# GpSimd, not ScalarE, makes the bf16 copies of queries and keys from the third batch on

## The chip, the cores and the metric

The kernel runs on the 8 cores of one Trainium2 chip. Each core has five engines with instruction queues of their own: TensorE (PE in the rows; its weight loads are PEld), VectorE (DVE), ScalarE (ACT), GpSimd (POOL) and SyncE (SP, which here only issues transfers). Every core runs the same program on its own share of the tokens of the second layer; the first layer, where the change lies, is computed on every core for all 8 batches. The metric is device time in microseconds of the slowest core. The profiled execution shown is that of core 1, the slowest of its run.

## The reference

Three layers, one behind the other, on x of shape (8, 128, 32, 32). The change touches the first only:

```python
x = (input - mean) * scale + shift                       # a batch norm
qkv = jnp.einsum('oc,bchw->bohw', pw_w, x)               # 1x1 convolution, 4 heads of 32 channels
q, k, v = jnp.split(qkv.reshape(b, 4, 96, h, w), 3, axis=2)
attn = jnp.einsum('bnchw,bncyx->bnhwyx', q, k) / np.sqrt(32)
attn = jax.nn.softmax(attn, axis=-1)                     # over x alone, in each row y
out = jnp.einsum('bnhwyx,bncyx->bnchw', attn, v)
out = einsum('oc,bchw->bohw', out_w, out) + out_b + input
# then: causal attention with 64 heads of 2 channels, and a mixture of 8 experts
```

So for each batch, queries, keys and values of 1024 tokens are projected, all 1024 x 1024 scores of 4 heads are formed, and the softmax runs over the 32 keys of one image row.

## The kernel before, in words

The first layer fills the stretch from 20 to 700 us. Its work is cut into 128 *pairs* t: 8 batches of 16 pairs, each pair 2 blocks of 128 keys by a step of 256 queries by 4 heads. Every engine walks over t in one loop and does for each t a fixed list of things that belong to different pairs, since each step of the work runs some pairs ahead of or behind another:

- PE, in this order: `raw(t + 8, 0)`, a rough product of bf16 queries and keys for the first half of the keys (L1072, called *first* here); in every fourth pair the spreading of the reciprocals (L1165); the exact scores of pair t in fp32 (L1097, with a bf16 guard subtracted, L1101); `raw(t + 8, 1)`, the rough product of the second half (L1072 again, *second*); in three pairs of four the sums (L1116); in six pairs of a batch a piece of the projection of the next batch (q and k at L1050, v at L1047, *prep*); and the weighting of the values for pair t - 7 (L1135).
- ACT: copies first out of PSUM as bf16 (L857), now and then the spread reciprocals (L863), takes exp of the scores in two halves (L883 twice), and then empties the prep (L829 and L830 for q and k, L821 for v).
- DVE: the maximum of second and of the copied first (L1495), a tree of maxima in bf16 (L1450, L1455), two multiplications of exp by reciprocals (L1439), and in every fourth pair a reciprocal (L1486).
- POOL has nothing to do between the set-up and the end of the first layer.

The maxima guide the guard, so the rough products of a batch begin 8 pairs ahead of it: first for batch b starts in the *local* pair 8 of batch b - 1. The preps of batch b lie in the local pairs 3 (queries, first half), 4 (queries, second half), 5 (keys, first half), 7 (keys, second half), 8 and 11 (values) of batch b - 1; I call the first four q0, q1, k0 and k1. So k1 is the last thing that first of the next batch needs, and it stands one pair ahead of it. Batches 0 and 1 are prepared otherwise (batch 1 by DVE, L1465 and L1466).

PSUM: first, second, each half of the scores, each spread and each prep take a double bank in turn out of three, in the order of the list `items`. An item on PE waits until the item three places ahead of it has been read (`pair_free`). For a prep that is when its fp32 copy is done (`prep_read`). Each prep of q and k is read twice out of PSUM by ACT: once to bf16 (`qh`, `kh`, for the rough product), once to fp32 (`qf`, `kf`, for the scores):

```python
act.activation(*prep_to(j, bf16=True), ACT.Identity, bias=bias).then_inc(b_half_act, 1)   # L829
act.activation(*prep_to(j), ACT.Identity, bias=bias).then_inc(b_prep_act, 1)              # L830
```

The two forms of the keys are laid out differently in a row of SBUF: in `kf` an image row's 32 keys are dealt out so that neighbours of one key row (index y) stand 4 fp32 words apart, in `kh` they stand side by side. The order of the work on each engine is that of the loop over t and of the table `PREPARED`; semaphores carry the rest.

Of the kernel before, what the change touches and what calls it, by code (L numbers as in the profile page):

```python
# [9 lines left out]
ACT = mybir.ActivationFunctionType  # L10
# [6 lines left out]
H = W = 32  # L17
T = H * W
HALF = T // 2
NT = T // P  # L20
# [23 lines left out]
STEPS = T // QS  # L44
SUB = NT // 2
# [15 lines left out]
PREPS = [(0,) + k for k in KINDS] + [PREPARED[t] for t in sorted(PREPARED)]  # L61
BY_VECTOR = [j for j, (b, kind, _) in enumerate(PREPS) if (b, kind) == (0, "k") or b == 1]
BY_SCALAR = [j for j in range(len(PREPS)) if j not in BY_VECTOR]
CENTRED_FROM = NPAIR - 6


# [43 lines left out]
def centres(t):  # L110

    h = t - CENTRED_FROM
    return h if 0 <= h < 2 * DRAINED else None
# [161 lines left out]
def hybrid_kernel(nc, a, out):  # L275
# [7 lines left out]
    with ExitStack() as ctx:  # L283
# [3 lines left out]
        def sem(name):  # L287
            return ctx.enter_context(nc.semaphore(name))
# [54 lines left out]
        def half(ap, th):  # L343
            return ap[:, th * HALF:(th + 1) * HALF]
# [9 lines left out]
        qf, kf = [[cut([T]) for _ in range(2)] for _ in range(2)]  # L354
        qh, kh = [[cut([T], BF16) for _ in range(2)] for _ in range(2)]
# [67 lines left out]
        def cv(c, n=1):  # L423
            return CV[:, c:c + n]
# [8 lines left out]
        def wt(what):  # L433
# [14 lines left out]

        b_prep, b_prep_act, b_prep_dve = [sem(n) for n in (
            "b_projected", "b_projected_copied_by_scalar", "b_projected_copied_by_vector")]  # L450
        b_half_act, b_half_dve = sem("b_bf16_made_by_scalar"), sem("b_bf16_made_by_vector")
        b_first, b_seen, b_second, b_both, b_level = [sem(n) for n in (
            "b_first_half_raw", "b_first_half_copied", "b_second_half_raw", "b_both_halves_compared", "b_max_levels")]
        b_max, b_moved, b_guard = [sem(n) for n in ("b_max", "b_max_turned", "b_guard")]
# [40 lines left out]
        def wait(eng, s, v):  # L495
            if v > 0:
                eng.wait_ge(s, v)

        def keys_of(ap):

            return ap.rearrange("p (c k) -> p k c", k=NT)
# [3 lines left out]
        def pair(kind, n):  # L505

            return bank(2 * (items.index((kind, n)) % 3), 2)

        def prep_read(eng, j):

            if j in BY_VECTOR:
                eng.wait_ge(b_prep_dve, BY_VECTOR.index(j) + 1)
            else:
                eng.wait_ge(b_prep_act, BY_SCALAR.index(j) + 1)

        def bf16_made(eng, b):

            for these, s in ((BY_SCALAR, b_half_act), (BY_VECTOR, b_half_dve)):
                n = [j for j in these if PREPS[j][1] != "v" and PREPS[j][0] <= b]
                if n:  # L520
                    eng.wait_ge(s, len(n))

        def prep_to(j, bf16=False):

            b, kind, th = PREPS[j]
            o = pair("prep", j)[:, 0:HALF]
            if kind == "k":
                y = slice(th * (H // 2), (th + 1) * (H // 2))
                if bf16:
                    return (kh[b % 2].rearrange("p (k a y) -> p k a y", k=NT, y=H)[:, :, :, y],  # L530
                            o.rearrange("p (y a k) -> p k a y", k=NT, a=W // NT))
                c = slice(th * (P // 2), (th + 1) * (P // 2))
                return kf[b % 2].rearrange("p (k c) -> p k c", k=NT)[:, :, c], keys_of(o)
            return half({"q": qh if bf16 else qf, "v": V0}[kind][b % 2], th), o

        def pair_free(pe, kind, n):

            i = items.index((kind, n)) - 3
            if i < 0:
                return  # L540
            kind, n = items[i]
            if kind == "centred":
                CA.after(pe, (f"xc{n % 2}", n // 2))
            elif kind == "prep":
                prep_read(pe, n)
            else:
                read = {"first": b_seen, "second": b_both, "scores": b_exp, "spread": b_spr}[kind]
                pe.wait_ge(read, n + 1)
# [139 lines left out]
        def _(pool):  # L688
# [22 lines left out]
            for n in range(NH0):  # L711

                v = spread[H * n:H * (n + 1), n, :].rearrange("p (y a) -> p y a", y=H)
# [4 lines left out]
            v = minus_same[:, :].rearrange("p (y a) -> p y a", y=H)  # L718
# [14 lines left out]
                CG.after(pool, (name, 0))  # L733


            pool.wait_ge(b_pv, NPAIR)
            pool.memset(V1.rearrange("p b n (s c) -> p (b n s) c", c=VS)[:, :, VS - 1:VS], 1.0).then_inc(d_set, 1)  # L737
            for i in range(TURNS):
                it, last, old, oldest = turn(i)
                if CLEARED <= i < CLEARED + 4:  # L740
# [4 lines left out]
                    n = B * T // 4  # L745
# [7 lines left out]
                if old not in (None, OWN_K, LAST):  # L753
                    to, n = (planes_q, nq) if old == OWN_Q else (planes[PLANE[old]], nk[old % 2])
# [38 lines left out]
        def _(act):  # L793
# [19 lines left out]
            def prepared(j):  # L813

                b, kind, _ = PREPS[j]
                act.wait_ge(b_prep, j + 1)
                if kind == "v":

                    if b >= 2:
                        act.wait_ge(b_pv, (b - 1) * STEPS * SUB)  # L820
                    act.activation(*prep_to(j), ACT.Copy).then_inc(b_prep_act, 1)  # L821
                    return
                if b >= 2:
                    act.wait_ge(b_qk, 2 * (b - 1) * STEPS * SUB)
                    act.wait_ge(b_second, (b - 1) * STEPS * SUB)
                if j == 0:
                    act.wait_ge(biases_copied, 1)
                bias = cv(c_bq if kind == "q" else c_bk)
                act.activation(*prep_to(j, bf16=True), ACT.Identity, bias=bias).then_inc(b_half_act, 1)  # L829
                act.activation(*prep_to(j), ACT.Identity, bias=bias).then_inc(b_prep_act, 1)  # L830

            for j in range(len(KINDS)):
                if j in BY_SCALAR:
                    prepared(j)
# [11 lines left out]
            for t in range(START, END):  # L846
# [18 lines left out]
                if g is not None:  # L865
                    b, q = g // STEPS, g % STEPS
# [3 lines left out]
                if g is not None:  # L870
                    b, q = g // STEPS, g % STEPS
# [6 lines left out]
                if 0 <= t < NPAIR:  # L878
                    wait(act, b_pv, t + 1 - RING)
                    slots = E0[:, 2 * t % (2 * RING):2 * t % (2 * RING) + 2, :].rearrange("p s (n q) -> p n s q", n=NH0)  # L880
                    for duo in range(2):
# [3 lines left out]
                                       ACT.Exp, scale=SCALE0).then_inc(b_exp, 1)  # L885
                if t in PREPARED and PREPS.index(PREPARED[t]) in BY_SCALAR:
                    prepared(PREPS.index(PREPARED[t]))
# [39 lines left out]
            def parts_of(it):  # L927
                return (planes_q, nq) if it == OWN_Q else (planes[PLANE[it]], nk[it % 2])

            for i in range(TURNS):  # L930
# [19 lines left out]
                if it is not None and it < B:  # L950
                    CP.after(act, ("va", it))
                    if it >= 2:
# [3 lines left out]
                                           bias=eps_c[:, 0:1]), ("dsd", it))  # L956
# [8 lines left out]
                if oldest not in (None, OWN_K, LAST):  # L965
                    to, n = parts_of(oldest)
# [5 lines left out]
                if old not in (None, OWN_K, LAST):  # L972
                    to, n = parts_of(old)
# [780 lines left out]
```

## Time and profile before

| what | us |
|---|---|
| median of the 3 runs shown | 1186.79 (1183.09 to 1188.0) |
| the profiled execution, its own time | 1182.67 |
| its span, core 1 (from first to last instruction) | 1180.9 |
| spans of the 8 cores | 1174.6 to 1180.9 |
| the first layer in it | 20 to 700 |

The device time of the profiled execution is its longest span and 1.8 us around it. It lies 4.1 us below the median of the three runs, so differences are worked out on the profiled execution and then put on the median.

### The profile page before, as it was taken

What the parts mean: (1) busy time and instruction counts of PE and PEld (TensorE: products, weight loads), DVE (VectorE), ACT (ScalarE), POOL (GpSimd) and SP (SyncE); (2) the same over time, 40 slices, a digit from 0 to 9 for tenths busy, and PEclk for the clock granted to TensorE, in tenths of its full rate; (3) what the DMA queues carried; (4) which work ended last, traced back from release to release, by engine and by line L of the source; (5) the groups of instructions that cost most, each with busy time, mean ns of one, the idle gap of its engine ahead of it and who ended that gap; (6) DMA issues with size and microseconds to landing.
All of it is one profiled execution on the core that took longest, in us unless ns stands there. A gap on an engine that the chain in (4) does not pass through costs nothing.

```text
span 1180.9 us, 28059 instructions; the slowest of 8 cores (1174.6 to 1180.9 us)
## 1 busy us (share of the span) xinstructions
PE 1054.3 (89%) x11923; PEld 511.5 (43%) x11923; DVE 868.1 (74%) x1406; ACT 832.5 (70%) x915; POOL 109.1 (9%) x137
## 2 busy tenths in 40 slices
PE   6788999898998999998989999783988989999798
PEld 3254455455454454554544434561322323323343
DVE  3569989989889898899898675999534545547724
ACT  4456777776777777777776536466978989989372
POOL 3000000000000000000000000666000203031200
PEclk8589999999999999999998999796989999989998
DMA  5000000000000000000000000256432213122000
GB/s 162 1 2 2 2 2 2 2 2 2 2 2 2 2 2 2 2 2 1 2 2 2 1 1 1 67 183 226 140 97 66 73 44 91 50 74 55 5 1 19
DMA packets 39784, 41.15 MB, mean 35 GB/s; under 512 B 15254, under 2 KB 34004, under 8 KB 39660
## 3 DMA queue, kind: packets, MB, share of 16 engines
q1 hardware_dynamic: 37600, 38.44, 11.0%
q8 instruction: 95, 1.56, 0.5%
q0 software_dynamic: 2048, 0.91, 0.4%
q14 instruction: 29, 0.24, 0.1%
q10 hardware_dynamic: 12, 0.00, 0.0%
HBM read 22.02 MB, written 17.29 MB: 33 GB/s over the span
## 4 chain that ended last, share of the span: by engine, by line
PE 51%; ACT 17%; DVE 14%; issue 10%; SPq 5%; DMA 2%; POOL 0%; ACTq 0%; DVEq 0%; POOLq 0%
ACT arena L918 10%; PE ps L1097 9%; PE ps L1135 7%; PE ps L1116 7%; DVE arena L1439 6%; PE ps L1072 4%; PE ps L1050 3%; SPq L607 3%; PE ps L1047 3%; ACT arena L883 3%; PE ps L1290 3%; PE ps L1270 2%; ACT arena L857 2%; PE ps L1165 2%; PE ps L1101 2%
## 5 line engine op out<-in xcount | busy, mean ns | idle before, releaser
L1439 DVE TENSOR_TENSOR arena<-arena 128x1024 f32<-128x1024 f32 x256 | 301.4, 1212 | 6.8 <-ACT arena L863 6.6
L883 ACT ACTIVATE arena<-ps 128x1024 f32<-128x1024 f32 x256 | 249.0, 1029 | 49.5 <-PE ps L1101 47.4
L918 ACT ACTIVATE arena<-ps 128x1536 f32<-128x1536 f32 x192 | 260.5, 1586 | 26.7 <-PE ps L1270 20.3
L1604 DVE TENSOR_TENSOR arena<-arena,mask 128x128 f32<-128x128 f32 x512 | 117.6, 292 | 129.7 <-ACT arena L918 129.7
L1495 DVE TENSOR_TENSOR arena<-ps,arena 128x1024 bf16<-128x1024 f32 x128 | 156.5, 1222 | 75.6 <-PE ps L1072 73.6
L857 ACT ACTIVATE arena<-ps 128x1024 bf16<-128x1024 f32 x128 | 131.0, 1024 | 105.6 <-PE ps L1072 104.1
L1097 PE MATMUL ps<-arena 32*128 32x256 f32 x2048 | 174.9, 412 | 11.2 <-DVE arena L1466 4.5
L1290 PE MATMUL ps<-arena 128*9 128x512 f32 (+7 forms) x2048 | 167.0, 425 | 6.6 <-DVE arena L1604 6.6
L1135 PE MATMUL ps<-arena 128*32 128x256 f32 x2048 | 139.5, 384 | 27.3 <-DVE arena L1439 26.2
L1116 PE MATMUL ps<-arena,same 128*32 128x256 f32 x2048 | 132.5, 388 | 0.0
L1097 PEld LDWEIGHTS ps<-arena 32*128 32x128 f32 x2048 | 98.0, 194 | 45.2 <-issue 39.3
L1270 PE MATMUL ps<-Yall,arena 51*128 51x512 bf16 (+7 forms) x768 | 92.3, 301 | 25.9 <-ACT arena L918 14.3
L1072 PE MATMUL ps<-arena 32*128 32x512 bf16 x512 | 104.7, 406 | 6.3 <-DVE arena L1495 4.2
L1135 PEld LDWEIGHTS ps<-arena 128*32 128x32 f32 x2048 | 57.9, 109 | 94.1 <-DVE arena L1439 36.3
L1270 PEld LDWEIGHTS ps<-Yall,arena 51*128 51x128 bf16 x768 | 37.1, 96 | 126.2 <-ACT arena L918 61.4
L1101 PE MATMUL ps<-arena,minus_same 32*128 32x256 bf16 x1024 | 89.2, 276 | 0.0
L1450 DVE TENSOR_TENSOR arena<-arena 128x1024 bf16<-128x1024 bf16 (+2 forms) x192 | 88.4, 461 | 0.2
L1116 PEld LDWEIGHTS ps<-arena,same 128*32 128x32 f32 x2048 | 57.3, 111 | 56.8 <-issue 30.0
L737 POOL MEMSET arena<- 128x1024 f32 x1 | 1.9, 1936 | 685.9 <-PE ps L1135 685.9
L1486 DVE RECIPROCAL arena<-ps 128x256 f32<-128x256 f32 x32 | 56.0, 1751 | 9.5 <-PE ps L1116 9.5
L1072 PEld LDWEIGHTS ps<-arena 32*128 32x128 bf16 x512 | 25.3, 93 | 84.8 <-issue 33.8
L1290 PEld LDWEIGHTS ps<-arena 128*9 128x9 f32 x2048 | 37.9, 90 | 52.4 <-DVE arena L1604 31.3
(211 smaller groups left out, 1069.1 us busy)
## 6 DMA issues: line engine op xcount, KB each, us to landing
arena<-kst SPq DMA_DIRECT2D x128, 96.0 KB, 2.3
kst<-arena SPq DMA_DIRECT2D x8, 768.0 KB, 3.9
X<-in_x SPq DMA_DIRECT2D x8, 512.0 KB, 10.2
kst<-arena SPq DMA_DIRECT2D x8, 512.0 KB, 5.0
attn<-arena SPq DMA_DIRECT2D x120, 18.0 KB
kst<-arena SPq DMA_DIRECT2D x8, 256.0 KB, 5.1
qst<-arena SPq DMA_DIRECT2D x12, 128.0 KB, 2.6
Yall<-qst SPq DMA_DIRECT2D x48, 24.0 KB
```

The costliest lines, as they stand in the source:

```text
L857: act.activation(seen[u // 2 % 3][:, 2 * (u % 2):2 * (u % 2) + 2, :].rearrange("p n k -> p (n k)"), pair("first", u), ACT.Copy).then_inc(b ...
L883: act.activation(slots[:, 2 * duo:2 * duo + 2], pair("scores", 2 * t + duo).rearrange("p (n s q) -> p n s q", n=2, s=2), ACT.Exp, scale=SC ...
L918: act.activation(ring[:, u % 4, c * BPC * HALF:(c + 1) * BPC * HALF], bank(BPC * (f % 2), BPC), ACT.Exp).then_inc(d_exp, 1)
L1072: mm = pe.matmul(half(o, n), qh[b % 2][rows, at:at + P], half(kh[b % 2][rows], half_of_keys), start=True, stop=True)
L1097: pe.matmul(o, kf[b % 2][rows, key:key + P], qf[b % 2][rows, at:at + QS], start=True, stop=False)
L1116: mm = pe.matmul(bank(7)[H * n:H * (n + 1), 0:QS], same[:, :], e[:, n * QS:(n + 1) * QS], start=p == 0 and s == 0, stop=p == SUB - 1 and s ...
L1135: mm = pe.matmul(bank(6)[D0 * n:D0 * (n + 1), 0:QS], V0[b % 2][:, v:v + D0], e[:, n * QS:(n + 1) * QS], start=p == 0 and s == 0, stop=p == ...
L1270: mm = pe.matmul(o, Kt[u % 4][row:row + QP, j * P:(j + 1) * P], Qt[q % 3][row:row + QP, b, :, OWN_T * j:OWN], start=True, stop=True)
L1290: mm = pe.matmul(o, V1[:, b, j, VS * (4 * s + g):VS * (4 * s + g + 1)], ring[:, (2 * p + g // 2) % 4, at:at + n], start=j == 0, stop=j == ...
L1439: dve.tensor_tensor(e, e, spread_r[g % 2], ALU.mult).then_inc(b_norm, 1)
L1495: dve.tensor_tensor(v, pair("second", u), v, ALU.max).then_inc(b_both, 1)
L1604: dve.tensor_tensor(v, v, m, ALU.min).then_inc(d_mask, 1)
```

## The change

For batches 2 to 7 (24 preps: 4 of each batch) ACT makes only the fp32 copy, now as the first thing behind the prep's matmul. POOL then reads that fp32 copy in SBUF and writes the bf16 copy. PE's first product of a batch waits for POOL's copies in place of ACT's. ACT's wait for the rough products two batches back moves to POOL, and ACT waits instead until POOL has read what it overwrites, two batches back. Nothing else moves.

```diff
+BY_GPSIMD = [j for j, (b, kind, _) in enumerate(PREPS) if b >= 2 and kind != "v"]
...
         def bf16_made(eng, b):
 
-            for these, s in ((BY_SCALAR, b_half_act), (BY_VECTOR, b_half_dve)):
-                n = [j for j in these if PREPS[j][1] != "v" and PREPS[j][0] <= b]
+            for these, s in ((BY_SCALAR, b_half_act), (BY_VECTOR, b_half_dve), (BY_GPSIMD, b_half_pool)):
+                n = [j for j in these if PREPS[j][1] != "v" and PREPS[j][0] <= b
+                     and (these is BY_GPSIMD or j not in BY_GPSIMD)]
...
+        def bf16_from(j):
+
+            b, kind, th = PREPS[j]
+            if kind == "q":
+                return half(qh[b % 2], th), half(qf[b % 2], th)
+            y = slice(th * (H // 2), (th + 1) * (H // 2))
+            return (kh[b % 2].rearrange("p (k a y) -> p k a y", k=NT, y=H)[:, :, :, y],
+                    kf[b % 2].rearrange("p (k y a) -> p k a y", k=NT, y=H)[:, :, :, y])
...
+            for j in BY_GPSIMD:
+                b = PREPS[j][0]
+                prep_read(pool, j)
+                pool.wait_ge(b_second, (b - 1) * STEPS * SUB)
+                pool.tensor_copy(*bf16_from(j)).then_inc(b_half_pool, 1)
...
                 if b >= 2:
                     act.wait_ge(b_qk, 2 * (b - 1) * STEPS * SUB)
-                    act.wait_ge(b_second, (b - 1) * STEPS * SUB)
+                    wait(act, b_half_pool, sum(PREPS[i][0] <= b - 2 for i in BY_GPSIMD))
...
-                act.activation(*prep_to(j, bf16=True), ACT.Identity, bias=bias).then_inc(b_half_act, 1)
+                if j not in BY_GPSIMD:
+                    act.activation(*prep_to(j, bf16=True), ACT.Identity, bias=bias).then_inc(b_half_act, 1)
                 act.activation(*prep_to(j), ACT.Identity, bias=bias).then_inc(b_prep_act, 1)
```

ScalarE before, from q0 to behind k0 of a batch (`ps` is PSUM, `arena` the SBUF that holds all buffers of this layer; L829 is the bf16 copy, L830 the fp32 copy):

```order
L829 ACTIVATE arena<-ps,CV 128x512
L830 ACTIVATE arena<-ps,CV 128x512
L857 ACTIVATE arena<-ps 128x1024
L883 ACTIVATE arena<-ps 128x2x2x256 x2
L829 ACTIVATE arena<-ps,CV 128x512
L830 ACTIVATE arena<-ps,CV 128x512
L857 ACTIVATE arena<-ps 128x1024
L883 ACTIVATE arena<-ps 128x2x2x256 x2
L829 ACTIVATE arena<-ps,CV 128x32x16
L830 ACTIVATE arena<-ps,CV 128x8x64
L857 ACTIVATE arena<-ps 128x1024
L863 ACTIVATE arena<-ps 128x1024
```

The same place in the changed kernel, where lines have new numbers (L849 is the fp32 copy, L876 the copy of first, L902 exp, L882 the spread):

```order
L849 ACTIVATE arena<-ps,CV 128x512
L876 ACTIVATE arena<-ps 128x1024
L902 ACTIVATE arena<-ps 128x2x2x256 x2
L849 ACTIVATE arena<-ps,CV 128x512
L876 ACTIVATE arena<-ps 128x1024
L902 ACTIVATE arena<-ps 128x2x2x256 x2
L849 ACTIVATE arena<-ps,CV 128x8x64
L876 ACTIVATE arena<-ps 128x1024
L882 ACTIVATE arena<-ps 128x1024
```

The bf16 copy ahead of each fp32 copy is gone, and the rest of ScalarE's list is as it was.

TensorE before, from the end of local pair 7 to the first scores of local pair 8 (L1135 the weighting, L1072 first, L1097 the scores; in brackets the semaphores waited for):

```order
L1135 MATMUL ps<-arena 32x256 [waits b_normalized]
L1135 MATMUL ps<-arena 32x256 x3
L1072 MATMUL ps<-arena 128x512 [waits b_bf16_made_by_vector,b_bf16_made_by_scalar,b_exp]
L1072 MATMUL ps<-arena 128x512
L1097 MATMUL ps<-arena 128x256 [waits b_projected_copied_by_scalar,b_both_halves_compared,b_guard]
```

And in the changed kernel (L1154 the weighting, L1091 first, L1116 the scores):

```order
L1154 MATMUL ps<-arena 32x256 [waits b_normalized]
L1154 MATMUL ps<-arena 32x256 x3
L1091 MATMUL ps<-arena 128x512 [waits b_bf16_made_by_vector,b_bf16_made_by_gpsimd,b_bf16_made_by_scalar,b_exp]
L1091 MATMUL ps<-arena 128x512
L1116 MATMUL ps<-arena 128x256 [waits b_projected_copied_by_scalar,b_both_halves_compared,b_guard]
```

No matmul moved; first has one wait more, on POOL's copies, and the scores, second and all later matmuls stand behind it.

## Rows read from the trace of the kernel before

**Rows 1.** Busy times from 20 to 700 us: PE, PEld, DVE, ACT, POOL, clock, DMA.
```profile
20.00:700.00 680.00, 625.07 (x8150) 335.39 (x8149) 578.88 (x692) 470.68 (x551) 2.02 (x1) 0.95 0.01 2
```

**Rows 2.** Waits of PE from 25 to 690 us: total, times, longest.
```profile
PE ps L1135 <- DVE arena L1439: 25.4, 17, 1.7
PE ps L1050 <- ACT arena L883: 7.0, 8, 0.9
```

**Rows 3.** ACT's fp32 copies, group by shape, 25 to 690 us: count, busy, mean ns, idle before.
```profile
L830 ACT ACTIVATE arena<-ps,CV 128x512 f32<-128x512 f32 x24 | 16.3, 680 | 0.0
```

**Rows 4.** Timeline, q0 to k0 of batch 3: start, length, engine, line.
```profile
225.46 0.39 PE L1072 MATMUL ps<-arena 32*128 32x512 bf16 x2
227.13 0.41 PE L1072 MATMUL ps<-arena 32*128 32x512 bf16 x2
...
229.66 0.69 ACT L829 ACTIVATE arena<-ps,CV 128x512 bf16<-128x512 f32 x1 [0.30 <-PE ps L1050]
230.25 0.68 ACT L830 ACTIVATE arena<-ps,CV 128x512 f32<-128x512 f32 x1
230.56 0.39 PE L1072 MATMUL ps<-arena 32*128 32x512 bf16 x2
230.99 1.02 ACT L857 ACTIVATE arena<-ps 128x1024 bf16<-128x1024 f32 x1
231.07 0.71 PE L1097 MATMUL ps<-arena 32*128 32x256 f32 x8
232.27 0.38 PE L1072 MATMUL ps<-arena 32*128 32x512 bf16 x2
232.52 1.02 ACT L883 ACTIVATE arena<-ps 128x1024 f32<-128x1024 f32 x1 [0.51 <-PE ps L1101]
233.59 0.70 PE L1050 MATMUL ps<-X,WT 128*128 128x512 f32 x1 [0.94 <-ACT arena L883]
```

**Rows 5.** Timeline of a pair whose scores wait for no prep.
```profile
252.87 0.39 PE L1072 MATMUL ps<-arena 32*128 32x512 bf16 x2
...
254.36 1.02 ACT L883 ACTIVATE arena<-ps 128x1024 f32<-128x1024 f32 x1
254.38 0.39 PE L1072 MATMUL ps<-arena 32*128 32x512 bf16 x2
```

**Rows 6.** Timeline around k1 of batch 3.
```profile
245.84 0.69 ACT L829 ACTIVATE arena<-ps,CV 128x512 bf16<-128x512 f32 x1 [0.29 <-PE ps L1050]
246.05 1.22 DVE L1439 TENSOR_TENSOR arena<-arena 128x1024 f32<-128x1024 f32 x1
246.73 0.39 PE L1072 MATMUL ps<-arena 32*128 32x512 bf16 x2
247.18 0.69 DVE L1450 TENSOR_TENSOR arena<-arena 128x1024 bf16<-128x1024 bf16 x1
248.41 0.41 PE L1072 MATMUL ps<-arena 32*128 32x512 bf16 x2
```

**Rows 7.** DVE's timeline: its idle time ahead of the maximum behind q0 and k0.
```profile
227.58 1.23 DVE L1495 TENSOR_TENSOR arena<-ps,arena 128x1024 bf16<-128x1024 f32 x1 [0.99 <-PE ps L1072]
238.86 1.23 DVE L1495 TENSOR_TENSOR arena<-ps,arena 128x1024 bf16<-128x1024 f32 x1 [1.51 <-PE ps L1072]
```

**Rows 8.** POOL's groups by shape: busy, mean ns, idle before.
```profile
L765 POOL CAST arena<-arena 128x512 bf16<-128x512 f32 x1 | 0.6, 609 | 0.6 <-DVE arena L1569 0.6
L729 POOL COPY Xo<-X 128x1024 f32<-128x1024 f32 x1 | 2.0, 2017 | 10.8 <-DMA X<-in_x 10.8
```

**Rows 9.** One DVE line where POOL works beside it: ns minimum, median, maximum.
```profile
L1544 DVE SCALAR_TENSOR_TENSOR arena<-arena,qkw x18: 739/752/1643, 738.9 to 813.5; 128x512 f32<-128x512 f32 x18
```

**Rows 10.** Timeline: POOL and DVE in turn, second layer.
```profile
778.44 1.15 POOL L761 TENSOR_TENSOR arena<-arena 128x512 f32<-128x512 f32 x1
779.28 0.85 DVE L1544 SCALAR_TENSOR_TENSOR arena<-arena,qkw 128x512 f32<-128x512 f32 x1
779.55 1.60 POOL L761 TENSOR_TENSOR arena<-arena 128x512 f32<-128x512 f32 x1
```

More of the change, by code:

```diff
@@ L450, in hybrid_kernel @@
             "b_projected", "b_projected_copied_by_scalar", "b_projected_copied_by_vector")]
-        b_half_act, b_half_dve = sem("b_bf16_made_by_scalar"), sem("b_bf16_made_by_vector")
+        b_half_act, b_half_dve, b_half_pool = [sem(f"b_bf16_made_by_{n}") for n in ("scalar", "vector", "gpsimd")]
         b_first, b_seen, b_second, b_both, b_level = [sem(n) for n in (
```

## The prediction

> **What bounds the kernel now.** I read the busy times of the stretch first, because the change lies in one layer: from 20 to 700 us PE is busy 625.1 of 680 us, DVE 578.9, ACT 470.7, POOL 2.0 [rows 1]. So PE is nearest to its limit, DVE next, ACT has 209 us to spare and POOL is empty. Then PE's waits, since a kernel so close to PE's limit moves only by what PE does or waits for: 25.4 us for DVE's multiplications, in 17 pieces, and 7.0 us for ACT's exp ahead of a prep [rows 2]. Nothing there waits for ACT's bf16 copies. Then the instructions that the change is about: L830 (fp32) runs 24 times at 680 ns with no idle time ahead of it, straight behind its twin L829 (bf16) [rows 3]. Last the timeline at the preps. The six batches run alike there, so I read batch 3 and multiply by 6.
>
> **What it removes: 24 bf16 copies on ACT.** From L829's start at 245.84 [rows 6] the fp32 copy would come first and end 0.68 later; today it ends some 0.59 later than that, since L830 starts 230.25 - 229.66 behind L829 [rows 4]. Who waits for the fp32 copy? It frees the double bank of the prep, and the scores of the next pair stand three items behind. At q1 L830 ends at 230.25 + 0.68 = 230.93, and the scores start at 231.07, although first was issued at 230.56 [rows 4]. So a semaphore of this kind takes about 0.14 us to act, which I use for every hand-over below. In a pair whose scores wait for no prep, second follows first by 254.38 - 252.87 = 1.51 us and exp starts 1.49 after first [rows 5]. At q1 these are 232.27 - 230.56 = 1.71 and 232.52 - 230.56 = 1.96; at q0 second follows after 227.13 - 225.46 = 1.67 [rows 4]. With the bank free 0.59 earlier, both q pairs should fall to the undisturbed pattern. At q0 that is worth 0.16. At q1 PE idles 0.94 ahead of the prep k0 at 233.59, which waits for exp (232.52 + 1.02) [rows 4], so there the whole 0.47 of exp counts. At k0 the next pair holds a spread and its scores wait for the copy of first, which ACT starts as soon as first is there: nothing gained. Per batch 0.16 + 0.47 = 0.63 us, if all of it is kept; 0.33 if only second's 0.16 and (0.20 less rounding) 0.17 is. What hides the rest of ACT's relief is that the copy of first starts at 230.99, 0.04 after first ends at 230.95 [rows 4]: ACT was waiting for PE anyway.
>
> **What it adds: a hop for k1.** Today first of the next batch is issued at 246.73, when the weighting is out of the way; L829's bf16 has been ready since 245.84 + 0.69 = 246.53 [rows 6]. So the old copy is hidden with 0.2 us to spare. Now the fp32 copy ends at 245.84 + 0.68 = 246.52, POOL gets the word at 246.66, copies, and PE gets the word 0.14 later. Two sizes are open.
>
> *The copy itself (c).* POOL's cast of 512 contiguous fp32 values took 0.609 us, its gather of 1024 values that lie 8 words apart 2.017 us [rows 8]. The queries are contiguous; the keys are read 4 words apart. The row nearest to the keys is the gather, half of it: c = 1.01 us. Bounds: 0.61 (the stride is free) and 1.15, POOL's two-input instruction over 512 values [rows 10]. The Trainium skill (GPSIMD Engine Reference, Performance pitfalls for Q7 kernels) says that reads whose step exceeds 8 bytes take about 2.9 cycles an element in place of 1.9; at its 1.2 GHz that is an estimate of 1.24 us for the keys, and the sum below would be 1.4 us larger by it. The gather's row, 1.97 ns an element, agrees in kind and is somewhat cheaper.
>
> *The port (w).* In the second layer DVE's L1544 takes 0.75 us alone and up to 1.64 beside POOL [rows 9]. The order can be read: POOL's instruction at 779.55 took 1.60 in place of 1.15, so it stood 0.45 until 780.00, when DVE's one of 779.28 was nearly done (its row ends at 780.13) [rows 10]. An instruction of one engine thus waits for the one running on the other, and a waiting POOL gets its turn between two of DVE. At k1 DVE runs L1439 from 246.05 to 247.27, with L1450 straight behind at 247.18 [rows 6]; both read two SBUF operands, as L1544 does. POOL asks at 246.66 and gets its turn, as there, 0.13 ahead of the end, at 247.14: w = 0.48. Bounds: 0, or one DVE instruction more, 0.48 + 0.69 = 1.17.
>
> The Trainium skill (SBUF — State Buffer, Practical consequences) speaks against this change here: a VectorE instruction with two SBUF inputs contends with a GpSimd one that reads SBUF, and the later one is blocked for the whole length of the other. The rows agree: 1.60 against 1.15. By the rule w is 0.48; were the ports free it would be 0 and the sum 2.9 us smaller.
>
> So first goes out at 246.66 + 0.48 + 1.01 + 0.14 = 248.29 in place of 246.73: PE stands 1.56 us. Of that 0.17 comes back, as second follows after 1.51 in place of 248.41 - 246.73 = 1.68. Net 1.39. PE runs its list in order, so the scores, second and the weighting behind first all go 1.39 later, DVE's next maximum waits for that second, and nothing behind gives it back: from there PE and DVE wait for each other in turn.
>
> **What else moves.** DVE is held while POOL copies: 0.6 us at q0, about 1.0 at k0, 1.0 at k1; at q1 it runs a reciprocal with PSUM as its one input, which I count at nothing. It has 0.99 us of idle time behind q0 and 1.51 behind k0 [rows 7], 1.04 there once PE comes 0.47 earlier; at k1 it waits for the late second. So all is hidden, at k0 barely; uncovered it would be 2.6 us a batch. The new wait on ACT (POOL's copies two batches back) was met some 80 us before. POOL's queue has nothing behind the copies until the layer ends.
>
> **Sum.** 6 x (1.39 - 0.63) = 6 x 0.76 = +4.6 us. The profiled execution would go from 1182.67 to 1187.3; on the median, 4.1 us above it, from 1186.79 to 1191.4, that is 0.4% slower. About 0.5% (5.9 us) is what a measurement of this kernel can tell from no change, so this is a loss just inside it.
>
> **Rivals.**
> *Slower: POOL loses the port.* If DVE's queued instruction goes first, w = 1.17, and k1 costs 1.56 + 0.69 - 0.17 = 2.08: 6 x (2.08 - 0.63) = +8.7, 1195.5. With c = 1.15 and gains of 0.33 it is 6 x (2.22 - 0.33) = +11.3, 1198.1. It decides from w + c above 1.71 us (5.9 / 6 + 0.63 + 0.17, less the two hand-overs' 0.07 past 246.73). For it: DVE starts L1450 at 247.18, before L1439's row ends, so there may be no gap [rows 6]. Against it: POOL got its turn between two such DVE instructions before [rows 10].
> *Slower: DVE becomes the bound.* If the idle time at q0, k0 and k1 did not cover DVE's 2.6 us a batch, up to 15.6 us come on top: 1207 at most. Against it are the gaps [rows 7]; it decides where k0's 1.04 is too short.
> *Same: the hop is cheap.* No port wait and a copy at 0.61: first at 246.66 + 0.61 + 0.14 = 247.41, 0.68 later, net 0.51: 6 x (0.51 - 0.63) = -0.7, 1186.1. Against it: the gather's price [rows 8].
> *Faster: ACT's time is on the path.* If all 24 x 0.59 = 14.2 us counted, less 6 x 1.39 = 8.3, the change would win 5.9: 1180.9, and more if the hop is cheap. For it: PE waits for exp [rows 2]. Against it: that wait is 7.0 us in all, at L1050.
>
> **How the numbers follow.** Forecast (port shared in turn, c near 1) 0.52, of which 0.12 above +0.5%; POOL loses the port 0.20; DVE the bound 0.05; cheap hop 0.18; ACT on the path 0.05. Faster 0.05; same 0.40 + 0.18 = 0.58; slower 0.12 + 0.20 + 0.05 = 0.37. The predicted time is 1191.4. The range goes from the cheap hop's 1186.1 less 1.9 for the spread of the runs, 1184.2, to 1198.1, the port lost with the dear copy; outside are the faster case, DVE as the bound and some of the runs' own spread.
>
> **What would show it.** The bf16 copy of q near 0.6 and of k near 1.0 us on POOL; of the k1 copies each lengthened by about 0.5 and DVE's L1450 behind it by about 1.0; PE idle some 1.5 us, 6 times, ahead of first, released by POOL; second 1.5 after first at q0 and q1, and PE's wait ahead of k0 halved. Wrong would be: no such wait on PE, a longer one, or DVE's maxima late in pairs in which they waited for PE.

## The result, and the profile after

The changed kernel takes 1191.76 us, the kernel before 1184.99 in the same comparison (medians of 6 runs each; 1188.45 to 1195.94 and 1182.27 to 1188.0). The ratio is 1.0059, with a 95% interval of 1.0033 to 1.0086: 6.8 us slower, where +4.6 was forecast. Medians and ratios, here and below, are of fast executions alone, since in some executions of these kernels, the kernel before among them, the cores of one die or both show a lower clock and take some per cent longer. The profiled execution took 1191.73 us; its slowest core is core 5, with a span of 1190.0. POOL's loop (L748 to L752) and some lines ahead of it are new, so the lines named before have other numbers: the copy that POOL makes is L752, ACT's fp32 copy L849, first and second L1091, the prep L1069, the weighting L1154, the spread L1184, exp L902, and on DVE the multiplications L1458, the tree L1469, the maximum L1514, the reciprocal L1505.

Busy times first, core 5, from 20 to 700 us (PE, PEld, DVE, ACT, POOL, then the clock), to be held against [rows 1]:

```profile
20.00:700.00 680.00, 618.41 (x8080) 335.23 (x8078) 587.74 (x690) 454.19 (x524) 31.77 (x25) 0.95 0.01 2
```

POOL's 29.7 us of copies are there, ACT has lost 16.5, and DVE has grown by 8.9 although it does the same work: it is held. Next PE's waits from 25 to 690 us (in all, times, longest), to be held against [rows 2]:

```profile
PE ps L1154 <- DVE arena L1458: 25.4, 17, 1.7
PE ps L1091 <- POOL arena L752: 9.3, 6, 1.5
PE ps L1069 <- ACT arena L902: 5.4, 8, 0.7
```

The first row is unchanged to the tenth. The second is the forecast new wait, 6 times 1.54 us ahead of first. The third fell from 7.0 to 5.4. Now the timeline of core 5 from q0 to k1 of batch 3 (start, length, engine, line, idle time before), which answers to [rows 4 to 7]:

```profile
230.92 2.35 DVE L1458 TENSOR_TENSOR arena<-arena 128x1024 f32<-128x1024 f32 x2
...
232.59 1.15 POOL L752 CAST arena<-arena 128x512 bf16<-128x512 f32 x1 [61.51 <-ACT arena L849]
...
233.19 1.10 DVE L1469 TENSOR_TENSOR arena<-arena 128x1024 bf16<-128x1024 bf16 x1
...
237.28 1.75 DVE L1505 RECIPROCAL arena<-ps 128x256 f32<-128x256 f32 x1
237.48 0.61 POOL L752 CAST arena<-arena 128x512 bf16<-128x512 f32 x1 [3.74 <-ACT arena L849]
...
237.62 0.39 PE L1091 MATMUL ps<-arena 32*128 32x512 bf16 x2
...
239.13 0.39 PE L1091 MATMUL ps<-arena 32*128 32x512 bf16 x2
...
240.19 0.70 PE L1069 MATMUL ps<-X,WT 128*128 128x512 f32 x1 [0.67 <-ACT arena L902]
...
242.11 1.57 POOL L752 CAST arena<-arena 128x512 bf16<-128x512 f32 x1 [4.01 <-ACT arena L849]
...
242.63 2.13 DVE L1458 TENSOR_TENSOR arena<-arena 128x1024 f32<-128x1024 f32 x1
244.69 0.68 DVE L1469 TENSOR_TENSOR arena<-arena 128x1024 bf16<-128x1024 bf16 x1
245.45 1.23 DVE L1514 TENSOR_TENSOR arena<-ps,arena 128x1024 bf16<-128x1024 f32 x1
...
251.50 2.35 DVE L1458 TENSOR_TENSOR arena<-arena 128x1024 f32<-128x1024 f32 x2
252.43 0.69 ACT L849 ACTIVATE arena<-ps,CV 128x512 f32<-128x512 f32 x1 [0.30 <-PE ps L1069]
253.18 1.61 POOL L752 CAST arena<-arena 128x512 bf16<-128x512 f32 x1 [9.50 <-ACT arena L849]
253.77 1.57 DVE L1469 TENSOR_TENSOR arena<-arena 128x1024 bf16<-128x1024 bf16 x1
...
254.94 0.39 PE L1091 MATMUL ps<-arena 32*128 32x512 bf16 x2 [1.54 <-POOL arena L752]
...
256.44 0.39 PE L1091 MATMUL ps<-arena 32*128 32x512 bf16 x2
...
256.87 1.23 DVE L1514 TENSOR_TENSOR arena<-ps,arena 128x1024 bf16<-128x1024 f32 x1 [1.53 <-PE ps L1091]
```

Read it in three places. **The gain:** at q1 second follows first after 239.13 - 237.62 = 1.51 us (1.71 before), and PE idles 0.67 ahead of k0's prep (0.94 before); from q1's first to that prep it is 240.19 - 237.62 = 2.57 us, where it was 233.59 - 230.56 = 3.03 [rows 4]. **The loss:** at k1 the fp32 copy ends at 252.43 + 0.69 = 253.12, POOL's copy at 253.18 + 1.61 = 254.79, and first goes out at 254.94 after PE has stood 1.54 us. **The port:** q0 and q1 are the same copy of the same shape, and take 1.15 and 0.61. At q0 DVE runs multiplications with two SBUF operands (until 233.27), at q1 a reciprocal that reads PSUM. At k1 POOL asks at 253.18 while DVE's last multiplication runs to about 253.8 (its row, of two, ends at 251.50 + 2.35 = 253.85), then copies until 254.79, and DVE's L1469 behind it takes 1.57 in place of 0.69.

The Trainium skill (SBUF — State Buffer, Who interferes with whom, Practical consequences) says that a VectorE instruction with two SBUF inputs contends with a GpSimd one that reads SBUF, that one with at most one SBUF input (outside the modes that use both ports) does not, and that the order of issue decides which of the two is blocked. The trace agrees: 1.15 us beside the multiplications, 0.61 beside the reciprocal.

**Where the rest went.** The batches of the first layer can be timed one by one, from the start of q0's copy to that of the next batch. Three of them on core 5 of the changed kernel (length, busy times of PE, PEld, DVE, ACT, POOL, clock):

```profile
148.88:232.59 83.71, 77.14 (x1028) 41.95 (x1024) 74.24 (x85) 57.14 (x66) 4.96 (x4) 0.96 0.01 2
232.59:313.07 80.48, 74.04 (x1028) 40.83 (x1024) 74.14 (x85) 57.14 (x66) 4.95 (x4) 1.00 0.01 2
313.07:396.50 83.43, 77.13 (x1028) 41.93 (x1024) 74.24 (x85) 57.14 (x66) 4.95 (x4) 0.96 0.01 2
```

and three on core 1 of the kernel before:

```profile
224.56:305.73 81.17, 75.85 (x1028) 41.34 (x1031) 72.03 (x85) 59.45 (x70) 0.00 (x0) 0.98 0.01 2
305.73:385.51 79.78, 74.31 (x1028) 40.85 (x1031) 71.95 (x85) 59.46 (x71) 0.00 (x0) 1.00 0.01 2
385.51:466.70 81.19, 75.87 (x1028) 41.62 (x1030) 72.03 (x85) 59.44 (x71) 0.00 (x0) 0.98 0.01 2
```

A batch at full clock takes 79.77 before and 80.48 after: 0.71 us more, 4.3 for six. The other batches differ in the granted clock alone: 1.4 us longer at 0.98, about 3 at 0.96. Over the eight cores, five batches each, the time above the shortest batch comes to 5.4 us a core before and 7.9 after. 4.3 + 2.5 = 6.8, the measured difference of the medians. That it meets to the tenth is luck: the 2.5 comes from one profile of each kernel, the device time is that of the slowest core alone, and in e10 the same two kernels lie 9.4 us apart. In the two profiled executions it is core 1's 4.2 against core 5's 9.1: 4.3 + 4.9 = 9.2, where 1191.73 - 1182.67 = 9.1.

When the clock falls is seen in slices of 2 us on core 5 (same columns) and on PE's row ahead of them:

```profile
218.00:220.00 2.00, 1.86 (x14) 0.88 (x16) 2.00 (x5) 0.60 (x1) 0.00 (x0) 0.65 0.00 0
220.00:222.00 2.00, 2.00 (x16) 1.19 (x16) 2.00 (x3) 1.01 (x2) 0.00 (x0) 0.50 0.00 0
222.00:224.00 2.00, 2.00 (x26) 0.94 (x18) 0.42 (x1) 0.54 (x2) 0.00 (x0) 0.50 0.00 0
224.00:226.00 2.00, 2.00 (x26) 0.95 (x28) 1.73 (x3) 1.84 (x2) 0.00 (x0) 0.65 0.00 0
```

```profile
171.23 0.39 PE L1091 MATMUL ps<-arena 32*128 32x512 bf16 x2 [1.54 <-POOL arena L752]
...
199.95 0.64 PE L1154 MATMUL ps<-arena 128*32 128x256 f32 x8 [1.27 <-DVE arena L1458]
...
218.13 0.69 PE L1154 MATMUL ps<-arena 128*32 128x256 f32 x8 [1.65 <-DVE arena L1458]
...
301.57 0.64 PE L1154 MATMUL ps<-arena 128*32 128x256 f32 x8 [1.65 <-DVE arena L1458]
```

0.50 is the level of 1.2 GHz. The fall comes right behind the 1.65 us that PE idles for DVE in local pair 1 (218.13), and none follows the 1.54 us at k1. The wait alone doesn't settle it: the same 1.65 us comes in the next batch (301.57), and that batch runs at full clock from end to end. PE idles as long in pairs 13 and 1 of the kernel before (1.27 and 1.65 at 275.39 and 293.58 on its core 1), and its clock falls there too, for 3.4 us (0.80, 0.50 and 0.84 in the three slices from 294 to 300) where it is nearly 7 here.

Counted in the two profiles, over the same 8 x 5 batches: the clock falls 27 times before and 31 times after. Of the 40 waits of 1.65 us it follows 24 before and 28 after, of the 40 of 1.27 us three in each, and of the 40 at k1 none. So there are hardly more falls; there are more long ones, 11 of nearly 7 us where the kernel before has 3, and the rest are half as long.

### The profile page after: what moved, and what is told of

The parts are those of the page before. It is cut to its first block, busy times and chain, and to the rows that moved or that the text cites. A ratio compares the mean times of both kernels' runs of the same rounds, so it can differ in the third digit from the quotient of the medians.

```text
span 1190.0 us, 28095 instructions; the slowest of 8 cores (1178.7 to 1190.0 us)
## 1 busy us (share of the span) xinstructions
PE 1055.9 (89%) x11923; PEld 514.1 (43%) x11923; DVE 881.4 (74%) x1406; ACT 818.5 (69%) x891; POOL 139.5 (12%) x161
## 3 DMA queue, kind: packets, MB, share of 16 engines
q8 instruction: 95, 1.56, 0.5%
## 4 chain that ended last, share of the span: by engine, by line
issue 39%; PE 27%; ACT 13%; DVE 9%; SPq 6%; POOL 3%; DMA 2%; POOLq 0%; ACTq 0%; DVEq 0%
ACT arena L937 10%; SPq L619 4%; PE ps L1116 4%; PE ps L1135 3%; DVE arena L1458 3%; POOL arena L752 2%; PE ps L1154 2%; PE ps L1309 2%; PE ps L1289 2%; PE ps L1069 1%; PE ps L1402 1%; PE ps L1369 1%; PE ps L1091 1%; PE ps L1066 1%; PE ps L1373 1%
## 5 line engine op out<-in xcount | busy, mean ns | idle before, releaser
L1458 DVE TENSOR_TENSOR arena<-arena 128x1024 f32<-128x1024 f32 x256 | 306.8, 1232 | 6.8 <-ACT arena L882 6.6
L902 ACT ACTIVATE arena<-ps 128x1024 f32<-128x1024 f32 x256 | 249.0, 1029 | 42.5 <-PE ps L1120 38.7
L876 ACT ACTIVATE arena<-ps 128x1024 bf16<-128x1024 f32 x128 | 130.9, 1024 | 130.7 <-PE ps L1091 130.7
L1514 DVE TENSOR_TENSOR arena<-ps,arena 128x1024 bf16<-128x1024 f32 x128 | 156.4, 1222 | 68.8 <-PE ps L1091 66.3
L1116 PE MATMUL ps<-arena 32*128 32x256 f32 x2048 | 176.1, 410 | 9.0 <-DVE arena L1485 4.5
L1154 PE MATMUL ps<-arena 128*32 128x256 f32 x2048 | 139.4, 384 | 27.3 <-DVE arena L1458 26.2
L1135 PE MATMUL ps<-arena,same 128*32 128x256 f32 x2048 | 133.3, 390 | 0.0
L1091 PE MATMUL ps<-arena 32*128 32x512 bf16 x512 | 104.4, 406 | 16.6 <-POOL arena L752 9.3
L1116 PEld LDWEIGHTS ps<-arena 32*128 32x128 f32 x2048 | 99.7, 194 | 37.8 <-issue 32.6
L1154 PEld LDWEIGHTS ps<-arena 128*32 128x32 f32 x2048 | 57.8, 109 | 94.1 <-DVE arena L1458 36.3
L1469 DVE TENSOR_TENSOR arena<-arena 128x1024 bf16<-128x1024 bf16 (+2 forms) x192 | 96.0, 500 | 0.2
L752 POOL CAST arena<-arena 128x512 bf16<-128x512 f32 x24 | 29.7, 1238 | 529.7 <-ACT arena L849 529.7
L1135 PEld LDWEIGHTS ps<-arena,same 128*32 128x32 f32 x2048 | 57.6, 111 | 56.4 <-issue 29.9
L1091 PEld LDWEIGHTS ps<-arena 32*128 32x128 bf16 x512 | 25.0, 93 | 100.2 <-issue 43.2
L1505 DVE RECIPROCAL arena<-ps 128x256 f32<-128x256 f32 x32 | 56.0, 1750 | 9.5 <-PE ps L1135 9.5
```

Source lines behind the costliest of these rows:

```text
L876: act.activation(seen[u // 2 % 3][:, 2 * (u % 2):2 * (u % 2) + 2, :].rearrange("p n k -> p (n k)"), pair("first", u), ACT.Copy).then_inc(b ...
L902: act.activation(slots[:, 2 * duo:2 * duo + 2], pair("scores", 2 * t + duo).rearrange("p (n s q) -> p n s q", n=2, s=2), ACT.Exp, scale=SC ...
L1091: mm = pe.matmul(half(o, n), qh[b % 2][rows, at:at + P], half(kh[b % 2][rows], half_of_keys), start=True, stop=True)
L1116: pe.matmul(o, kf[b % 2][rows, key:key + P], qf[b % 2][rows, at:at + QS], start=True, stop=False)
L1135: mm = pe.matmul(bank(7)[H * n:H * (n + 1), 0:QS], same[:, :], e[:, n * QS:(n + 1) * QS], start=p == 0 and s == 0, stop=p == SUB - 1 and s ...
L1154: mm = pe.matmul(bank(6)[D0 * n:D0 * (n + 1), 0:QS], V0[b % 2][:, v:v + D0], e[:, n * QS:(n + 1) * QS], start=p == 0 and s == 0, stop=p == ...
```

## The experiments

The table sums up what is used below. *Shortest batch* is the least of the 40 batch periods of a profile (8 cores, 5 each), that is one at full clock; *lowered* counts the batches over 0.3 us above it; *excess* is the mean over cores of the time above it in five batches. The ratio is to the kernel before, run beside it. The excess comes from one profile each and is coarser than the rest. Six times the difference of the shortest batches and the difference of the excess, added up, meet the difference of the mean spans of the cores within 1.5 us in each of the ten runs; the device time, that of the slowest core, scatters more (e1, e2 and e10 by 2 to 3 us).

| kernel | shortest batch, us | lowered, of 40 | excess, us | ratio (95%) |
|---|---|---|---|---|
| before | 79.77 | 24 | 5.4 | |
| changed | 80.48 | 30 | 7.9 | 1.0059 (1.0033 to 1.0086) |
| e1_k1_stays_on_act | 79.08 | 18 | 3.6 | 0.9963 (0.9949 to 0.9978) |
| e2_only_k1_on_gpsimd | 81.16 | 24 | 4.7 | 1.0080 (1.0052 to 1.0108) |
| e3_keys_read_side_by_side | 80.02 | 25 | 6.3 | 1.0018 (0.9999 to 1.0036) |
| e4_k1_one_pair_earlier | 78.73 | 21 | 4.1 | 0.9929 (0.9911 to 0.9948) |
| e5_matmuls_in_the_wait | 80.79 | 30 | 7.7 | 1.0071 (1.0051 to 1.0092) |
| e6_before_k1_earlier | 79.41 | 18 | 3.2 | 0.9961 (0.9943 to 0.9979) |
| e7_before_preps_in_0_to_3 | 79.03 | 12 | 2.2 | 0.9937 (0.9916 to 0.9958) |
| e8_gpsimd_preps_in_0_to_3 | 78.39 | 2 | 0.7 | 0.9888 (0.9865 to 0.9912) |
| e9_matmuls_in_waits_for_dve | 80.47 | 1 | 0.5 | 1.0003 (0.9984 to 1.0023) |
| e10_changed_kernel_again | 80.48 | 30 | 8.1 | 1.0089 (1.0066 to 1.0112) |

### e1: k1's copy goes back to ACT

```diff
-BY_GPSIMD = [... if b >= 2 and kind != "v"]
+BY_GPSIMD = [... if b >= 2 and (kind == "q" or (kind, th) == ("k", 0))]
...
+                    if j not in BY_GPSIMD:
+                        act.wait_ge(b_second, (b - 1) * STEPS * SUB)
```

> GpSimd makes only q0, q1 and k0; ScalarE makes k1 both ways as before. Theory (the loss is the hop ahead of first, the gain is the double bank that comes free earlier behind q0 and q1): PE's 9.3 us of waits for GpSimd are gone and the 0.46 and 0.16 us a batch stay, 6 x 0.63 = 3.8 us less than before, ratio to before 0.997; each batch 79.2 us at the full clock (before 79.8, after 80.5). Rival (what costs is VectorE held by GpSimd's reads, 0.5 us at q0 and 0.9 at k0): no faster than before, ratio 1.000 to 1.005, a batch 79.8 or more.

1179.10 us against 1182.93. The shortest batch is 79.77 - 79.08 = 0.69 us below the kernel before. PE's waits (25 to 690 us, core 7) hold none for POOL, and the one for exp stays at the changed kernel's value:

```profile
PE ps L1156 <- DVE arena L1460: 25.4, 17, 1.7
PE ps L1071 <- ACT arena L904: 5.4, 8, 0.7
```

So the gain is real and comes from the three other copies: 0.69 a batch where 0.63 was predicted.

### e2: only k1's copy is GpSimd's

```diff
+BY_GPSIMD = [... if b >= 2 and (kind, th) == ("k", 1)]
```

(with the same wait on ACT as in e1)

> GpSimd makes only k1; ScalarE makes q0, q1 and k0 both ways as before. Theory: the hop alone, 6 x 1.39 = 8.3 us slower than before, ratio 1.007, a batch at the full clock 81.2 us, PE waiting 1.5 us for GpSimd six times. Rival (held VectorE at q0 and k0 costs a share of the loss, the hop less than that): a batch at the full clock under 80.5, ratio 1.003 or less.

1193.15 us against 1182.93. The shortest batch is 81.16 - 79.77 = 1.39 above the kernel before, the predicted 1.39. PE's waits (core 1) have the changed kernel's POOL row beside the exp row of the kernel before, and the six copies take 1609 to 1611 ns:

```profile
PE ps L1093 <- POOL arena L752: 9.3, 6, 1.5
PE ps L1071 <- ACT arena L904: 7.0, 8, 0.9
```

e1 and e2 split the change: -0.69 and +1.39 add up to 0.70, and the changed kernel has 0.71. The excess of e2 (4.7) is no higher than that of the kernel before (5.4), with the full stall at k1 in it. The stall isn't wholly without a part, though: of 40 such waits here two are followed by a lowered clock, one of them on core 3 (PE's row, then slices of 2 us):

```profile
167.80 0.39 PE L1093 MATMUL ps<-arena 32*128 32x512 bf16 x2 [1.55 <-POOL arena L752]
```

```profile
169.00:171.00 2.00, 1.99 (x26) 0.69 (x18) 1.23 (x2) 1.88 (x3) 0.00 (x0) 0.63 0.01 4
171.00:173.00 2.00, 2.00 (x14) 1.48 (x7) 2.00 (x3) 0.32 (x1) 0.00 (x0) 0.51 0.00 0
```

### e3: the keys lie side by side for GpSimd's read

```diff
-                    kf[b % 2].rearrange("p (k y a) -> p k a y", k=NT, y=H)[:, :, :, y])
+                    kf[b % 2].rearrange("p (k c) -> p k c", k=NT)[:, :, th * (P // 2):(th + 1) * (P // 2)]
+                    .rearrange("p k (a y) -> p k a y", y=H // 2))
```

GpSimd reads the same number of keys, but next to one another, so the bf16 keys, which enter the guard alone, stand in another order.

> The changed kernel, but GpSimd's copies of the keys read 64 fp32 values side by side where it read every fourth, so the keys reach the bf16 buffer in another order and the guard is another one. Theory: a key copy takes 0.61 us by itself in place of 1.07, so k1's copy 1.15 in place of 1.61 and PE's wait 1.1 in place of 1.54: 6 x 0.46 = 2.8 us faster than the changed kernel, a batch at the full clock 80.0 us, ratio to before about 1.001 to 1.003. Rival (the copy's length is the port wait and dispatch, not the stride): no change against the changed kernel, copies still 1.6 us, ratio 1.006.

1184.99 us against 1182.93. k0's and k1's copies on core 0, and PE's wait there:

```profile
237.18 1.08 POOL L753 CAST arena<-arena 128x512 bf16<-128x512 f32 x1 [4.01 <-ACT arena L850]
248.26 1.15 POOL L753 CAST arena<-arena 128x512 bf16<-128x512 f32 x1 [10.00 <-ACT arena L850]
```

```profile
PE ps L1092 <- POOL arena L753: 6.5, 6, 1.1
```

k1's copy fell from 1.61 to 1.15 and the shortest batch by 80.48 - 80.02 = 0.46. The reading step of 4 words thus costs 0.46 us a copy. What stays of k1's 1.15 above q1's 0.61 is the wait for the port, 0.54. Copy and port wait are told apart: with the step 1.07, the port about 0.5.

### e4: k1's prep one pair earlier

```diff
-... else (3, 4, 5, 7, 8, 11)):
+... else (3, 4, 5, 6, 8, 11)):
```

> The changed kernel with the second key prep of every batch from the third on in local pair 6 in place of 7, one pair (5 us) ahead of first. Theory: GpSimd's copy is done long before first asks for it, PE does not wait for GpSimd, and 6 x 1.39 us come back: about 3.8 us faster than before, ratio 0.997, a batch at the full clock 79.2 us, unless the prep costs more in pair 6. Rival (the place of the copy does not matter, VectorE's held time does): still slower than before, ratio 1.004 or more.

1175.01 us against 1182.93. PE no longer waits for POOL, and k1's copy, now beside another piece of DVE's list, takes 1.12 us (core 5):

```profile
241.90 1.12 POOL L752 CAST arena<-arena 128x512 bf16<-128x512 f32 x1 [5.44 <-ACT arena L849]
```

The shortest batch is 80.48 - 78.73 = 1.75 below the changed kernel's, more than the 1.39 of the hop. e6 shows why.

### e6: the same move in the kernel before

The edit is e4's, made in the kernel before.

> The kernel before (ScalarE makes both copies, GpSimd none) with the second key prep one pair earlier, in local pair 6: the control of the run that did this with GpSimd's copies and came to 0.993, a batch at the full clock of 78.73 us. Theory (GpSimd's copies win 0.7 us a batch by freeing the bank, the move a further 0.36): a batch 79.4 us, ratio about 0.998. Rival (the move does it all, GpSimd's copies nothing): 78.7 us, ratio 0.993.

1179.36 us against 1183.21; the shortest batch falls by 0.36 to 79.41. So the place of k1 is worth 0.36 by itself, 1.39 + 0.36 = 1.75 is what e4 took off, and between e6 and e4 GpSimd's copies give 79.41 - 78.73 = 0.68: the gain of e1 again, with a fourth copy off ACT that brings nothing more.

### e5: PE works while it waits for k1

```diff
                 if at == 0 and half_of_keys == 0:
+                    if b >= 2 and duo == 0:
+                        for n in range(2):
+                            pe.matmul(half(pair(kind, u), n), wt("q0"), half(X[:, b, :], n), start=True, stop=True)
                     bf16_made(pe, b)
```

The two extra matmuls write into the bank that first overwrites.

> The changed kernel with two matmuls more ahead of PE's wait for GpSimd, six times: they write the bank that first is about to write, take 1.2 of the 1.54 us of the wait, and first overwrites them. So PE waits as long but works in the wait. What is open: a batch at the full clock grew by 0.70 us, 4.2 in six, but the median by 7.0, and the changed kernel's cores show more time at the lower clock. Theory (the idle time at first is what lowers the clock): the batches of 83.4 us go, the ratio to before falls to about 1.0035. Rival (the clock falls for what PE does elsewhere, in the pairs in which it waits for VectorE): batches of 81.9 and 83.4 us stay, ratio 1.005 to 1.007.

1191.48 us against 1183.21. The wait for POOL is gone from PE's list, since PE is busy in it, yet 30 of 40 batches are still lowered and the excess is 7.7 (7.9 without the matmuls). The shortest batch is 80.79 - 80.48 = 0.31 longer for the added work. So the idle time at first isn't what makes up the surplus.

### e7 and e8: the four preps in local pairs 0 to 3

```diff
-... else (3, 4, 5, 7, 8, 11)):
+... else (0, 1, 2, 3, 8, 11)):
```

e7 is the kernel before with this edit, e8 the changed kernel with it.

> The kernel before (no copies by GpSimd) with the four preps of queries and keys in local pairs 0 to 3, where PE waits for VectorE's multiplications, in place of 3, 4, 5 and 7. Theory (PE's 1.1 us of each prep fall into its waits there, and VectorE is not slowed by a prep): up to 4 us a batch less, 1 us for each prep, ratio 0.98 to 0.99. Rival (what VectorE then waits for comes later too): no gain, 0.998 to 1.002.

> The changed kernel with the same four places, local pairs 0 to 3. PE does not wait for GpSimd, but VectorE has no idle time there and sets the pace. Theory (VectorE held by GpSimd's reads costs nothing in the changed kernel only because it idles in pairs 3 to 7): here each copy holds VectorE for 0.5 to 1.0 us that nobody gives back, so 2 to 3 us a batch, 12 to 18 us more than the same places without GpSimd. Rival (held VectorE is free anywhere): as fast as without GpSimd, or faster by the bank's 0.6 us a batch.

e7: 1175.21 us, e8: 1170.09, against 1183.21. I had expected much more of e7, and of e8 that DVE, held by POOL in pairs in which PE waits for it, would cost 2 to 3 us a batch. Both expectations fell. e7's shortest batch is 0.74 below the kernel before, and e8's is another 79.03 - 78.39 = 0.64 lower. In e7 PE still waits 23.1 us for DVE's multiplications, where it was 25.4, so the preps took only 2.3 us of those waits; why not more is not shown. DVE on e8's core 0:

```profile
213.92 2.76 DVE L1458 TENSOR_TENSOR arena<-arena 128x1024 f32<-128x1024 f32 x2
...
217.53 1.22 DVE L1514 TENSOR_TENSOR arena<-ps,arena 128x1024 bf16<-128x1024 f32 x1 [0.24 <-PE ps L1091]
...
221.27 1.19 DVE L1469 TENSOR_TENSOR arena<-arena 128x256 bf16<-128x256 bf16 x1
223.50 1.22 DVE L1514 TENSOR_TENSOR arena<-ps,arena 128x1024 bf16<-128x1024 f32 x1 [1.04 <-PE ps L1091]
```

DVE is held there (1.19 for a tree step that takes 0.28 alone, 2.76 for two multiplications in place of 2.35), and then waits for PE: the preps, put into these pairs, make PE the later one in them. The held time is hidden again. e8 keeps the whole gain of the change with no wait for POOL, nearly no lowered clock (2 batches of 40), and is the fastest of all kernels here, 1.1% below the kernel before.

### e9: PE works while it waits for DVE

```diff
                 for s in range(2):
+                    if s == 1 and (t + L_PV) % 16 in (1, 13) and t >= 0:
+                        for n in range(2):
+                            pe.matmul(bank(6)[:, QS:2 * QS], wt("q0"), X[:, 0, 0:QS], start=True, stop=True)
                     pe.wait_ge(b_norm, 2 * t + s + 1)
```

This changes part of the computation: the extra matmuls start a sum in the bank in which the weighted sum is open, and the output comes out with a relative error of 0.054, which I put down to a lost part of that sum. The time is that of the changed kernel with two more matmuls in pairs 13 and 1 of each batch.

> The changed kernel with two small matmuls more (128x256 fp32, 1.1 us together, into a part of a bank that nobody reads before it is written again) ahead of the second half of the weighting in local pairs 13 and 1, where PE waits 1.27 and 1.65 us for VectorE and behind which its clock falls. PE waits as long but works in the wait. Theory (PE's idle time there is what the lower clock follows): the batches of 81.9 and 83.4 us give way to 80.5, the ratio to before falls from 1.006 to 1.001 or less. Rival (the clock falls for another reason): batches of 81.9 to 83.4 stay, ratio 1.005 to 1.008.

1183.29 us against 1182.88: with more work the kernel is as fast as the one before, and 9.0 us faster than the changed kernel's 1192.24 in the same comparison. Two batches on core 4, and PE's waits there:

```profile
226.31:306.81 80.50, 76.16 (x1037) 42.17 (x1032) 74.16 (x85) 57.12 (x66) 4.95 (x5) 1.00 0.01 2
306.81:387.30 80.49, 76.15 (x1036) 42.19 (x1032) 74.16 (x85) 57.12 (x66) 4.95 (x4) 1.00 0.01 2
```

```profile
PE ps L1157 <- DVE arena L1461: 10.6, 17, 1.7
PE ps L1091 <- POOL arena L752: 9.3, 6, 1.5
```

The wait for POOL is untouched, that for DVE is down from 25.4 to 10.6, and 39 of 40 batches run at full clock with the changed kernel's period. So the lowered stretches depend on what PE does in its waits for DVE in pairs 13 and 1. Whether it is the idle time there or the added work that counts, this run doesn't separate. e7 and e8 point to the idle time, without adding work: there PE's two waits a batch are 1.26 to 1.29 us, none of 1.65 is left, and 12 and 2 batches are lowered. But they move the preps as well, so this is an argument and not shown.

### e10: the changed kernel once more

There is no edit.

> The changed kernel itself once more, beside the run with matmuls in the waits for VectorE, for its share of batches at the lower clock in a second profile. If the surplus over 6 x 0.70 = 4.2 us belongs to this kernel: batches above 80.48 us again make up 7 to 9 us in five batches on the mean of the cores, ratio 1.005 to 1.007. If it was the draw of one profile: 4 to 6 us as before the change, ratio 1.0035.

1192.24 us against 1182.88, 1.0089, with an excess of 8.1 and again 30 of 40 batches lowered. The surplus over the kernel before is no accident of one profile: in the 12 executions of the changed kernel (here and in the result) the mean span of the cores is 1184.5 us at a mean granted clock of 0.940, in the 45 of the kernel before beside these runs 1177.3 at 0.943. That is 7.2 us, where the shortest batches account for 4.3.

## Why the prediction was right, and where it was short

- **What it adds, the hop at k1.** Right in place, count and size: 6 waits for POOL of 1.54 us (1.56 predicted), second 1.50 behind first, and +1.39 a batch in e2 (1.39 predicted). Inside it two sizes make up for one another: the wait for the port and the copy are 1.61 together (1.49 predicted: e3 puts the copy at 1.07 where the gather's row gave 1.01, and the port at 0.54 where 0.48 stood), while POOL starts 253.18 - 253.12 = 0.06 after the fp32 copy and not 0.14. That the whole came out so close is partly luck. The gather's row was the nearer guide for the copy. By the Trainium skill (GPSIMD Engine Reference, Performance pitfalls for Q7 kernels) the keys' copy would have been an estimate of 1.24 us; the traces have 1.11 and 1.12 where a copy of keys is hardly held (e8's k0 and e4's k1).
- **What it removes.** Right, a little low: 0.69 a batch (e1; 0.68 from e6 to e4, 0.64 from e7 to e8) where 0.63 was predicted. Second follows first after 1.51 at q0 and q1, as said, and q1's first and k0's prep stand 0.46 us nearer (0.47 said). The 0.06 left over isn't assigned to a row. One sign was wrong: PE's wait ahead of k0 was to be halved and fell from 0.94 to 0.67. The exp that it waits for comes 0.47 earlier, but second ahead of the wait comes 0.20 earlier too, and 0.94 - 0.47 + 0.20 = 0.67; the gain is in the prep's place and not in the wait.
- **What else moves.** DVE's held time is 74.14 - 71.95 = 2.2 us a batch (2.6 predicted) and hidden. k0 was called barely covered: there DVE's maximum at 245.45 follows the tree's end at 245.37 with no idle time, where 1.51 stood before [rows 7]. The prediction named the port's wait for the k1 copy alone; q0's and k0's copies wait 0.5 as well (1.15 and 1.57), at no cost.
- **The sum.** 0.76 a batch was predicted, 0.71 measured at full clock: 4.3 us of the 4.6. The rivals are out: had POOL lost the port, k1's copy would have been longer by a DVE instruction than 1.61; had the hop been cheap, PE would have gone on 0.68 us later at k1 and not after a wait of 1.54; had DVE become the bound, e1, which keeps DVE's held time at q0 and k0, would not have gained; had ACT been on the path, e1 would have won 3 x 0.59 = 1.77 us a batch and not 0.69.
- **The step that was short** is the sum's silent one, that the granted clock stays as it was. It had no term; it measured 2.5 us (5.4 to 7.9 of excess; 2.7 in e10's profile). e9 shows that the excess is a price of the lowered clock by taking nearly all of it away, the part that the kernel before also pays included: 8.1 falls to 0.5, and 1192.24 us to 1183.29. The forecast of 1191.4 came near the measured 1191.76 by luck: it was put on a median of 1186.79, which six runs put at 1184.99; from there the sum gives 1189.6, and the clock about the rest. The loss also came out clear of noise (3.9 to 10.2 us), where the prediction had called it just inside what can be told from no change.

**What stays open:** why the changed kernel has longer lowered stretches than the kernel before (12 batches over 2 us above the shortest, against 6), when PE's waits in pairs 13 and 1 are the same 1.27 and 1.65 us, and why one such wait is followed by a fall and the next is not. The hop at k1 alone doesn't do it (e2: 4.7), the idle time at k1 neither (e5), and without the hop it is less (e1: 3.6, e4: 4.1). No run here tells what in the work around these waits decides.

## What to carry to other kernels

A copy that goes to an idle engine through the copy of another becomes a chain, and its price is paid only where somebody waits within the next pair: move the producer of the last one earlier, and the offload that cost 0.71 us a batch gains as much (e4's batch lies 0.68 below e6's, e8's 0.64 below e7's). Where two engines contend for a port, look which instructions of the other run at that moment: the same copy took 0.61 or 1.15 us. When a kernel's time has stretches at a lowered clock, time a repeating piece of it at full clock first; what is left then is a second question, with waits and experiments of its own.

## What the runs showed of the hardware

- POOL, asking while DVE has instructions queued back to back, got its turn when the running one was done: k1's copy took 1.61 us, 0.54 more than its own 1.07, and DVE's next one 0.88 more.
- A cast of 512 values from fp32 to bf16 takes POOL 0.61 us from contiguous values and 1.07 (worked out from e3) to 1.12 (read in e4) at a step of 4 words.
- The word from ACT to POOL took 0.06 us, from POOL to PE 0.15.
- Behind PE's 1.54 us of waiting for POOL the clock fell in none of 80 cases in the two profiles of the changed kernel, in 2 of 40 in e2 and in 1 of 40 in e9. Behind its 1.65 us for DVE it fell in 28 of 40 cases in the first profile of the changed kernel and in 24 of 40 in the kernel before, so neither wait decides by itself.
- Two matmuls of 256 columns in each of two waits a batch took the excess from 8.1 to 0.5 us and made a kernel with more work 9.0 us faster.
